# Attention layer over 128 graphs: VectorE's step reordered, with reciprocal and factors inside the adjacency's sum and the turn of the squares last

### What is the reference?

```python
h = jnp.maximum(_layernorm(x, axis=-1), 0.0)
q = (h @ Wq.T)          # 12 heads of 32
k = (h @ Wk.T)
v = (h @ Wv.T + bv)
a = einsum('bnhd,bmhd->bhnm', q, k) * SCALE + adj[:, None, :, :]
pad_mask = jnp.all(a == 0, axis=-1)
a = jnp.where(pad_mask[..., None], -jnp.inf, a)
a = jnp.nan_to_num(jax.nn.softmax(a, axis=-1))
o = einsum('bhnm,bmhd->bnhd', a, v).reshape(B, N, HIDDEN)
x = x + (o @ Wo.T + bo)
```

### Which lines change?

In a VectorE step the mean follows the statistics directly; the reciprocal stands behind the first two banks of the adjacency's sum, then the low part of h and the factors, then the other two banks; the turn of the squares goes to the end, behind the output rows and the largest absolute score. No other engine's order changes.

```diff
             def step(s):
-                if there(s - 1):
-                    invert(s - 1)
                 if there(s + 7):
                     statistics(s + 7)
-                if there(s - 1):
-                    factors(s - 1)
-                if there(s + 7):
                     mean(s + 7)
                 if s % 2 and there(s - 5):
                     rest_of_o(s - 5)
                     rest_of_o(s - 4)
                 if there(s):
-                    for j in range(quads):
-                        bias_scores(s, j)
+                    bias_scores(s, 0)
+                    bias_scores(s, 1)
+                if there(s - 1):
+                    invert(s - 1)
                 if there(s + 4):
                     rest_of_h(s)
                 if there(s - 1):
-                    turn_squares(s - 1)
+                    factors(s - 1)
+                if there(s):
+                    bias_scores(s, 2)
+                    bias_scores(s, 3)
                 if there(s - 5):
                     make_out(s - 5)
                 if there(s):
                     zero_rows(s)
+                if there(s - 1):
+                    turn_squares(s - 1)
```

### Where does the old version spend its time?

One profiled execution on the slowest core, in us unless ns is written; L12 is line 12 of the kernel. 1 busy time (PEld: TensorE's weight loads), 2 busy tenths in 40 slices (PEclk: granted clock), 3 DMA queues, 4 the chain that ended last, 5 costly groups with the idle time before them and its releaser, 6 DMA issues.

```text
span 1112.3 us, 37846 instructions
## 1 busy us (share of the span) xinstructions
PE 1091.3 (98%) x12324; PEld 1025.3 (92%) x12324; DVE 1055.4 (95%) x4235; ACT 886.7 (80%) x3858; POOL 827.9 (74%) x1159
## 2 busy tenths in 40 slices
PE   6899999999999999999999999999999999999998
PEld 5789999999999999999999999999999999999996
DVE  5899999999999999999999999999999999999986
ACT  4787887887887888788788888878878878887875
POOL 5677877877877877877777778778778778778754
PEclk9999999999999999999999999999999999999999
DMA  5377787787777777877877877877877877778764
GB/s 188 94 240 232 237 266 227 244 261 224 254 253 227 258 241 231 258 245 226 268 235 224 269 228 234 267 230 237 264 223 250 257 226 255 247 228 256 226 201 142
DMA packets 147379, 260.56 MB, mean 234 GB/s; under 512 B 16240, under 2 KB 131184, under 8 KB 147184
## 3 DMA queue, kind: packets, MB, share of 16 engines
q1 hardware_dynamic: 129328, 160.62, 44.7%
q10 hardware_dynamic: 17856, 97.53, 28.6%
HBM read 134.61 MB, written 123.47 MB: 232 GB/s over the span
## 4 chain that ended last, share of the span: by engine, by line
PE 94%; ACT 3%; DVE 2%; issue 1%; POOL 1%; DMA 0%; ACTq 0%; POOLq 0%
PE ps_turn L445 70%; PE ps_scores L496 10%; PE ps_turn L507 8%; PE ps_turn L458 5%; ACT probs L708 2%; DVE scores L867 1%; ACT qk_t L681 0%; POOL h_rows L334 0%; DMA x_in<-in_x 0%; PE ps_turn L614 0%; PE ps_scores L458 0%; PE ps_scores L445 0%; POOL rstd L327 0%; ACT attn_t L736 0%; DVE h_lo L854 0%
## 5 line engine op out<-in xcount | busy, mean ns | idle before, releaser
L708 ACT ACTIVATE probs<-scores,minus_max 128x128 f32<-128x128 f32 x1536 | 597.7, 394 | 107.5 <-DVE minus_max L867 107.5
L350 POOL TENSOR_TENSOR probs<-probs,factor 128x512 f32<-128x512 f32 x381 | 386.2, 1042 | 263.1 <-DVE factor L900 263.1
L867 DVE CUSTOM_DVE_ANT_0 scores<-ps_scores,adj_in 128x128 f32<-128x128 f32 x1536 | 334.5, 286 | 4.4 <-PE ps_scores L496 3.7
L708 ACT ACTIVATION_READ_ACCUMULATOR probs<-scores,minus_max 128x1 f32 x1536 | 294.8, 192 | 0.0
L885 DVE STREAM_TRANSPOSE turned<-probs 128x1536 f32<-128x1536 f32 x125 | 221.8, 1774 | 0.4 <-POOL probs L350 0.4
L876 DVE TENSOR_REDUCE max_abs<-scores 128x12 f32<-128x1536 f32 x128 | 221.7, 1732 | 0.0
L445 PE MATMUL ps_turn<-h_hi,w_k_hi 128*128 128x256 f32 x576 | 167.8, 291 | 4.8 <-DVE h_lo L854 3.2
L445 PE MATMUL ps_turn<-h_hi,w_q_hi 128*128 128x256 f32 x576 | 167.2, 290 | 4.0 <-DVE h_lo L854 4.0
L445 PE MATMUL ps_turn<-h_hi,w_q_lo 128*128 128x256 f32 x576 | 162.6, 282 | 0.0
L445 PE MATMUL ps_turn<-h_lo,w_q_hi 128*128 128x256 f32 x576 | 162.5, 282 | 0.0
L445 PE MATMUL ps_turn<-h_lo,w_k_hi 128*128 128x256 f32 x576 | 162.2, 282 | 0.0
(11 more groups left out here) (86 smaller groups left out, 2374.0 us busy)
## 6 DMA issues: line engine op xcount, KB each, us to landing
aside<-turned SPq DMA_DIRECT2D x500, 192.0 KB, 4.9
attn_t<-aside ACTq DMA_DIRECT2D x124, 768.0 KB, 5.9
x_in<-in_x SPq DMA_DIRECT2D x128, 192.0 KB, 6.3
out_rows_dram<-out_rows SPq DMA_DIRECT2D x128, 192.0 KB, 4.3
adj_in<-in_adj SPq DMA_DIRECT2D x128, 64.0 KB, 5.4
turned<-aside SPq DMA_DIRECT2D x1, 768.0 KB, 5.4
w_q<-in_L_gnn_Wq SPq DMA_DIRECT2D x1, 576.0 KB, 5.3
w_k<-in_L_gnn_Wk SPq DMA_DIRECT2D x1, 576.0 KB, 6.4
```

The lines of the kernel that those rows point to most:

```text
L350: nc.gpsimd.tensor_tensor(probs[:, b, of, :], probs[:, b, of, :], factor[:, b, of].unsqueeze(2).to_broadcast([128, quads, nodes]), ALU.mul ...
L708: last = nc.scalar.activation(probs[:, b, h, :], scores[:, b, h // quads, h % quads, :], ACT.Exp, scale=-1.0, bias=minus_max[:, b, h // qu ...
L867: last = nc.vector.tensor_tensor_reduce(out=scores[:, graph % 2, t, j, :], in0=ps_scores[j][:, t * nodes:(t + 1) * nodes], in1=adj_in[:, p ...
```

### What were the times without the change?

| what | value |
|---|---|
| time, median of 3 runs | 1113.95 us (1113.77 to 1114.33) |
| profiled execution: its own time, its span | 1114.1 us, 1112.3 us |
| TensorE busy (matmul) / VectorE / ScalarE / GpSimd | 98% / 95% / 80% / 74% of the span |
| the same from 400 to 700 us, in which TensorE's granted clock is 1.00 | 300.0 / 291.9 / 243.4 / 229.1 us of 300 |
| chain that ended last | TensorE 94%, ScalarE 3%, VectorE 2%, issue 1%, GpSimd 1% |
| VectorE, mean of one: turn of the squares L885 | 1774 ns |
| VectorE, mean of one: largest absolute score L876 | 1732 ns |
| VectorE, adjacency's sum L867, 12 in a step | 334.5 us busy in 1536 |
| GpSimd, normalise L350, 3 in a step | 386.2 us busy in 381 |

### What was predicted before the run?

The prediction took TensorE to bound the kernel, with VectorE nearly as full; nothing in the steady steps plus 0 to 1 us in the tail gave 1114.4 us, range 1111.5 to 1120.

### Did it help?

Change in run time: -0.20%.

| | before | after |
|---|---|---|
| time, median | 1113.92 us (1112.96 to 1114.34, 15 runs) | 1111.54 us (1110.70 to 1113.92, 15 runs) |
| ratio, 95% interval | | 0.9980 (0.9972 to 0.9988) |
| profiled execution: time, span | 1114.1, 1112.3 us | 1112.16, 1110.4 us |

The change makes the kernel 2.4 us faster, 0.2%. These are the span and the busy times of the page of after; TensorE's share is what it was.

The account below looks back on a forecast made before the run.

Parts of the forecast that it names:

- they can only become longer: Steady steps, 400 to 700 us: TensorE busy all 300, so VectorE's order can't shorten them, only lengthen them through a wait.
- a term for the steady steps: Steady part of the forecast sum: the change adds or saves nothing there.
- VectorE's own sum: VectorE's step: closing the reciprocal's 0.11 us gap and losing the mean's overlap of some 0.1 about cancel; length unchanged.
- the turn, behind the reduction, just finds its probabilities: End of VectorE's step: factors come about 3.3 us later, with 3.5 us of VectorE work behind them before the turn.
- GpSimd's wait for the factors: GpSimd in each step: it waits 2.0 us for the factors, which come about 3.3 us later; its product takes 3.04.
- SyncE's queue puts the squares aside later: SyncE's queue: the turn ends about 2.8 us later, GpSimd's x + bo is later; writes start some 2.2 us later.
- The 0 to 1 us for the tail: Tail: GpSimd's backlog and the later squares meet TensorE's waits, adding 0 to 1 us.
- ScalarE's stall at the fetch: ScalarE's fetch, one step on: about 1 us to spare, may stall shortly, inside ScalarE's 20% idle.
- the strongest way named to the other side: Loop: late squares or turn stall 0.1 us in each of 126 steps, about 1127 us; slower by over 0.2%: 0.30.

### Why was the prediction wrong?

The forecast was no change, 1114.4 us; measured were 1111.54 us against 1113.92, at the very edge of the stated range, whose lower end no sentence of the prediction argued for. The kernel became 2.4 us faster, clear of noise. The main cause is the start-up: from 32 to 67 us of the trace the change gains 1.9 us, and from there to the end nothing is gained or lost. The larger part of it is that VectorE makes the low part of h sooner, which by itself took 1.4 us off the kernel.

**The step that failed** was to take the steady steps for the whole kernel: TensorE is busy all 300 of 300 us there, so "they can only become longer", and the sum had a term for the steady steps and one for the tail, none for the start-up. But between 30 and 40 us TensorE was busy 7.0 of 10 us, and in five start-up steps it waited 6.1 us for VectorE's low part of h, which this change moves forward by two banks of the adjacency's sum, 1.3 us. Two things follow from the new order in the start-up. The first was tried alone and was also taken out of the change; the second was only taken out of the change.

- *The low part of h comes sooner.* With this part alone the kernel took 1112.76 us, 1.4 us less, and 1.3 us of that stand in the start-up of its trace. The whole change without it took 1116.44, 2.3 us more than before, but there the start-up was no slower: 3.1 us came from steady steps, of which two took 16.88 to 16.89 us in place of 16.84. In the start-up the part does two things. It keeps TensorE's clock up: in step 1 TensorE waited 2.04 us for the low part, and its granted clock then was 0.62 on the mean of 4.5 us; in the trace of the change the wait is 0.77 us and the clock stays at 1.00. And it shortens the waits of the later start-up steps: the one ahead of step 5 falls from 1.45 to 0.29 us, and step 5 comes 8.50 us after step 4 in place of 9.30. With ten spare matmuls in the wait of step 1 and nothing else changed, the matmuls behind it began as late as before but at full pace, and the next step came 1.54 us sooner. The step behind that took half of this back, so that 0.85 us was left in the trace and 0.3 in the median (1113.81 us, 1114.15 before). In 14 of 54 runs of the kernel before the clock did not fall (a mean granted clock of 1.000, against 0.998), and they were only 0.2 to 0.5 us faster than the others. So the clock is the smaller part of the 1.4 us by the times, and the larger part of the 1.3 us by the single traces; how the two parts share is not settled.
- *The reciprocal no longer waits at the head of the step.* Before, VectorE began a start-up step only when ScalarE's last exponential of the graph before was there, a wait of 0.5 to 0.6 us, and ScalarE in turn waited for VectorE's first two banks (1.35 to 1.4 us). With the reciprocal behind those banks VectorE's step falls from 7.85 to 7.54 us. The whole change with only the reciprocal back at the head took 1112.51 us, 1.35 us under before: the 1.0 us that the low part of h alone doesn't give is gone again. The traces put this part at 0.5 us (1.88 us gained from step 1 to step 7 by the change, 1.40 with the reciprocal at the head), and the intervals of the two ratios overlap (0.9972 to 0.9988 and 0.9980 to 0.9998), so its size is not known better than 0.5 to 1.0 us.

The turn at the end, which names the change, gives nothing where the reciprocal still stands at the head: added to the early low part of h it took 1112.55 us, against 1112.76 without it. Whether the reciprocal's place gives its share without the turn at the end was not tried.

**What held.** That steady steps don't become shorter: two of them take 16.84 us before and after. That VectorE's own sum stays: it is busy 876.0 and 874.8 of the 900 us from 100 to 1000. That the turn, behind the reduction, just finds its probabilities: in the step shown GpSimd ends them at 507.66 us and the turn begins at 507.85. That GpSimd's wait for the factors stays at 2.0 us a step, only later. That SyncE's queue puts the squares aside later, behind the later x + bo: 510.55 us after, 508.75 before once the 1.9 us shift is taken off, so 1.8 us and not 2.2.

**What was feared and did not come.** The 0 to 1 us for the tail: from the last rounding of h to the end both kernels take 51.9 us. ScalarE's stall at the fetch: from 100 to 1000 us it waits for VectorE's maxima and TensorE only. And the strongest way named to the other side was a slower one, so nothing in the text priced a gain.

**What stays open.** The traces give 1.9 us, the medians 2.4; the profiled execution of after took 1112.16 us, 0.6 above its median, so other executions gain somewhat more than the one seen. When the first steps begin varies by up to 0.9 us between the traces (step 1 at 32.1 to 33.0 us), which is as much as some of the differences told here. In the kernel before the clock fell in 40 of 54 runs, and in the changed one in 3 of 15 by the mean granted clock, which were no slower than the rest; why it falls in some executions and not in others is not shown. Why the low part of h, left late in the whole change, makes the steady steps longer was not isolated.

### What carries over to other kernels?

Where the bottleneck engine is full in the steady part, an order of work can still gain or lose in the first steps, where that engine isn't full yet: read the waits of the start-up as a stage of its own, and price a wait there with the slower pace that may follow it. An instruction at the head of an engine's step that needs the last result of another engine couples the two; put it behind work that the other engine is waiting for. A gain in one start-up step is paid out only as far as the loops behind it let it pass: two kernels that gained 1.5 and 1.7 us in one step kept 0.85 in their traces, and 0.3 and 0.5 in their medians.

### What did the runs show of the hardware?

In the trace of the kernel before, TensorE's clock fell to the lower of its two levels behind a wait of 2.04 us, with 18 matmuls in the stretch from 32 to 36.5 us, and returned at about 40.3 us. The length of the wait alone does not decide it: in one trace it fell behind a wait of 1.94 us, in three others it stayed up behind one of 1.91 or 1.92 us at the same place, and in 14 of 54 runs of the kernel before the mean granted clock shows no fall. The paces behind the wait, 0.21 us for 256 columns and 0.32 for 384, are those of 1.2 GHz (256 / 1.2 = 213 ns, 384 / 1.2 = 320 ns). The Trainium skill, "TensorE: Matmul & The Clock Gate", Part 1, gives the gate these two states, 1.2 and 2.4 GHz, and says that activity releases the throttle; by that rule a filled wait keeps the pace, and the trace with ten spare matmuls agrees: the granted clock there is 1.00 in place of 0.62.

The same drop cost 1.5 us up to the next step in one kernel, of which 0.85 us was left behind that step, and nothing in another, where it came some 4 us earlier and was over before the third product.
